# Cross-attention and block-quantized FFN on eight cores: another order of transfers and of every engine's program, twelve idle products in small groups

**Trace summary.** How to read it: one execution, slowest core, us unless ns; L and a number is a source line. 1 busy time by engine, 2 the same in 40 slices (tenths; PEclk the granted TensorE clock), 3 DMA queues, 4 the chain that set the end, 5 groups by cost and what they waited for, 6 DMA issues and landing times.

```text
span 159.0 us, 2005 instructions; the slowest of 8 cores (155.2 to 159.0 us)
## 1 busy us (share of the span) xinstructions
PE 133.0 (84%) x735; PEld 78.4 (49%) x743; DVE 116.4 (73%) x135; ACT 91.0 (57%) x139; POOL 45.4 (29%) x59
## 2 busy tenths in 40 slices
PE   2995889299995756976998579989999999999991
PEld 1345787199943246762533154444545434445540
DVE  4000993797999889449998999899999999965000
ACT  0005411203555948669699995998999582532811
POOL 7000110293481014307037306226040242220000
PEclk9999999955999995577899857999999999999999
DMA  5889999999927061000000960000161956869411
GB/s 155 227 254 310 323 287 347 288 355 343 334 108 268 2 212 52 0 2 0 4 0 0 147 257 0 4 0 0 28 112 68 152 134 117 184 113 216 122 66 66
DMA packets 22855, 22.49 MB, mean 141 GB/s; under 512 B 16366, under 2 KB 16750, under 8 KB 21950
## 3 DMA queue, kind: packets, MB, share of 16 engines
q1 hardware_dynamic: 22846, 22.37, 50.3%
HBM read 16.37 MB, written 2.10 MB: 116 GB/s over the span
## 4 chain that ended last, share of the span: by engine, by line
PE 32%; DVE 24%; DMA 15%; POOL 11%; issue 6%; SPq 6%; ACT 5%; DVEq 0%; POOLq 0%; ACTq 0%
DMA w_in<-in_w_fc 11%; PE proj_ps L893 8%; PE attn_ps L893 7%; PE attn_ps L791 7%; DVE q_raw L1060 5%; DVE q_top L1035 4%; POOL live L383 4%; DMA hqT<-h_val 4%; PE fc_ps L853 3%; PE turn_ps L722 3%; DVE h_top L1076 3%; DVE q_val L1070 3%; DVE q_top L1021 2%; POOL rstd L376 2%; SPq L238 2%
## 5 line engine op out<-in xcount | busy, mean ns | idle before, releaser
L853 PE MATMUL fc_ps<-wfcT,xqT 128*128 128x512 bf16 x122 | 32.7, 416 | 4.2 <-ACT fc_ps L562 2.0
L853 PEld LDWEIGHTS fc_ps<-wfcT,xqT 128*128 128x128 bf16 x128 | 13.1, 105 | 21.9 <-issue 8.8
L1085 DVE SCALAR_TENSOR_TENSOR h_val<-hid,h_val 128x2048 bf16<-128x2048 f32 (+1 forms) x9 | 18.4, 2049 | 1.8 <-POOL h_val L352 1.8
L574 ACT ACTIVATE hid<-fc_ps 128x1024 f32<-128x1024 f32 x16 | 16.3, 1023 | 5.2 <-PE fc_ps L853 5.2
L1060 DVE SCALAR_TENSOR_TENSOR q_raw<-w_in,q_mid 128x2048 bf16<-128x2048 f32 x8 | 18.3, 2288 | 1.2 <-POOL q_mid L339 1.2
L1035 DVE TENSOR_REDUCE q_top<-w_in 128x64 f32<-128x2048 f32 x7 | 16.0, 2279 | 4.1 <-DMA w_in<-in_w_fc 4.1
L722 PE MATMUL turn_ps<-identb,q_val 128*128 128x128 bf16 x160 | 14.3, 248 | 4.7 <-ACT wfcT L490 3.2
L1076 DVE TENSOR_REDUCE h_top<-hid 128x64 f32<-128x2048 f32 x8 | 18.1, 2279 | 0.0
L337 POOL TENSOR_SCALAR q_pow<-q_top 128x64 f32<-128x64 int16 x8 | 4.5, 557 | 45.9 <-DVE q_top L1035 30.3
L562 ACT ACTIVATE fc_ps<-bfc 128x1024 f32<-128x1024 f32 x16 | 16.4, 1034 | 1.1 <-PE fc_ps L810 1.1
L722 PEld LDWEIGHTS turn_ps<-identb,q_val 128*128 128x128 bf16 x160 | 12.7, 116 | 8.7 <-issue 4.5
(11 more groups left out here) (103 smaller groups left out, 201.8 us busy)
## 6 DMA issues: line engine op xcount, KB each, us to landing
w_in<-in_w_proj SPq DMA_DIRECT2D x4, 1024.0 KB, 6.5
w_in<-in_w_fc SPq DMA_DIRECT2D x3, 1024.0 KB, 20.3
xin<-in_x SPq DMA_DIRECT2D x2, 1024.0 KB, 15.6
out<-x SPq DMA_DIRECT2D x8, 256.0 KB, 2.6
w_in<-in_w_fc SPq DMA_DIRECT2D x4, 256.0 KB, 5.6
hid<-in_WkT SPq DMA_DIRECT2D x1, 1024.0 KB, 7.5
x<-in_WqN SPq DMA_DIRECT2D x1, 1024.0 KB, 12.3
x<-in_WvT SPq DMA_DIRECT2D x1, 1024.0 KB, 14.0
```

Source lines behind the costliest of these rows:

```text
L574: nc.scalar.activation(hid[T % HID_RING][:, u * HALF:(u + 1) * HALF], fc_ps[u][:, :], ACT.Gelu, scale=UNSCALE).then_inc(staged, 1)
L853: mm = nc.tensor.matmul(fc_ps[u][:, j * E:(j + 1) * E], xqT[:, T, c, :], wfcT[:, c, cols], start=False, stop=(c == KC - 1), skip_group_che ...
L1085: nc.vector.scalar_tensor_tensor(out=h_val[:, n % H_RING, b.start * BLK:b.stop * BLK].rearrange("p (b j) -> p b j", j=BLK), in0=hid[n % HI ...
```

**Old kernel.**

| what | before |
|---|---|
| time, median of 3 runs | 160.83 us (160.76 to 160.87) |
| the profiled execution | 160.79 us, span 159.0 us on its slowest core, no. 4 |
| TensorE (PE) busy | 133.0 us, 84% |
| VectorE (DVE) busy | 116.4 us, 73% |
| ScalarE (ACT) busy | 91.0 us, 57% |
| GpSimd (POOL) busy | 45.4 us, 29% |
| transfers | 22.49 MB, mean 141 GB/s |
| granted TensorE clock, mean of the cores | 0.870 to 0.935 |

**Reference program.**

```python
# x (4, 2048, 512); ctx (4, 77, 512); mask (4, 2048, 77): 0 = masked
def attention(query, kv, mask):          # one head of width 512, fp32
    q, k, v = query @ Wq.T + bq, kv @ Wk.T + bk, kv @ Wv.T + bv
    attn = where(mask == 0, -inf, (q @ k.T) / sqrt(512))
    return (softmax(attn) @ v) @ Wo.T + bo
def block_quant(v):                      # blocks of 32 along the last dimension
    scale = exp2(floor(log2(max(amax(abs(v)), 2**-126))) - 3)
    return round(v / scale) * scale
def lowprec_linear(x, w, b):
    return block_quant(x) @ block_quant(w).T + b
x = x + attention(layernorm(x), ctx, mask)
h = gelu(lowprec_linear(layernorm(x), w_fc, b_fc))     # 512 -> 2048, exact gelu
out = x + lowprec_linear(h, w_proj, b_proj)            # 2048 -> 512
```

**Modification.** Only the order of the steps is changed, on all engines and in the list of transfers, and the small groups of idle products: before, one group of 24 and two of 3; after, two groups of 2 ahead of the 24, and four of 2 among the first fp32 products. The orders in which blocks are quantized (QUANT), turned (UNITS) and the small products run (JOBS) change with it. No step is added or removed beside these products. The diff is cut after the middle of the lists of ScalarE, TensorE and VectorE.

```diff
--- before.py
+++ after.py
@@ -53,8 +53,8 @@
 
 
 QUANT = [
-    ("wfc", 0), ("wfc", 1), ("wfc", 2), ("wfc", 3), ("x", 0), ("wp", 0), ("x", 1), ("wp", 1), ("x", 2),
-    ("wp", 2), ("wp", 3), ("x", 3),
+    ("wfc", 0), ("wfc", 1), ("wfc", 2), ("wfc", 3), ("x", 0), ("wp", 0), ("wp", 1), ("x", 1), ("wp", 2),
+    ("wp", 3), ("x", 2), ("x", 3),
 ]
 PLACE = {job: i for i, job in enumerate(QUANT)}
 W_JOBS = [job for job in QUANT if job[0] != "x"]
@@ -64,8 +64,8 @@
 LAST = ALL_TILES - 1
 UNITS = [
     ("wfc", 0, 0), ("wfc", 0, 1), ("wfc", 1, 0), ("wfc", 1, 1), ("wfc", 2, 0), ("wfc", 2, 1), ("wfc", 3, 0),
-    ("wfc", 3, 1), ("x", 0, 0), ("wp", 0, 0), ("x", 1, 0), ("wp", 0, 1), ("wp", 1, 0), ("wp", 1, 1),
-    ("x", 2, 0), ("wp", 2, 0), ("wp", 2, 1), ("wp", 3, 0), ("wp", 3, 1), ("x", 3, 0), ("hid", 7, 0),
+    ("x", 0, 0), ("wfc", 3, 1), ("wp", 0, 0), ("wp", 0, 1), ("x", 1, 0), ("wp", 1, 0), ("wp", 1, 1),
+    ("wp", 2, 0), ("wp", 2, 1), ("wp", 3, 0), ("wp", 3, 1), ("x", 2, 0), ("x", 3, 0), ("hid", 7, 0),
     ("hid", 7, 1), ("hid", 7, 2),
 ]
 UNIT = {unit: k for k, unit in enumerate(UNITS)}
@@ -73,8 +73,8 @@
 
 
 JOBS = [
-    ("k", 0), ("k", 1), ("k", 2), ("xT0", 0), ("k", 3), ("xT0", 1), ("key_bias", 0), ("xT0", 2), ("keys", 0),
-    ("v", 0), ("key_mean", 0), ("xT0", 3), ("v", 1), ("v", 2), ("v", 3), ("xT1", 0), ("xT1", 1), ("xT1", 2),
+    ("k", 0), ("xT0", 0), ("xT0", 1), ("xT0", 2), ("k", 1), ("k", 2), ("k", 3), ("keys", 0), ("key_bias", 0),
+    ("key_mean", 0), ("xT0", 3), ("v", 0), ("v", 1), ("v", 2), ("v", 3), ("xT1", 0), ("xT1", 1), ("xT1", 2),
     ("xT1", 3),
 ]
 JOB = {job: j for j, job in enumerate(JOBS)}
@@ -291,28 +291,28 @@
                 for s in stored:
                     sp.wait_ge(s, 16 * (ALL_TILES // 2))
 
+            load("wk")
             load_part(0)
             load_part(1)
-            load("wk")
+            load("bias")
+            load_part(2)
             load("ctx")
             load("columns")
-            load_part(2)
             load_rows(0)
             load_part(3)
             load("wq")
+            load_weights(1)
+            load_weights(2)
+            load_rows(1)
             load("wv")
-            load_weights(1)
-            load_rows(1)
-            load("bias")
-            load("bo")
-            load_weights(2)
             load("wo")
             load_weights(3)
+            load("bo")
+            load_weights(4)
             load("bfc")
-            for n in range(4, 7):
+            for n in range(5, 8):
                 load_weights(n)
             flip(0)
-            load_weights(7)
             flip(1)
             store(0)
             flip(2)
@@ -321,8 +321,9 @@
             flip(4)
             store(2)
             flip(5)
+            store(3)
             flip(6)
-            for n in range(3, 8):
+            for n in range(4, 8):
                 store(n)
             last_stores()
 
@@ -415,26 +416,26 @@
 
             prepare()
             w_scale("wfc", 0)
+            rstd_1(0)
             w_scale("wfc", 1)
-            rstd_1(0)
+            mask_bias(0)
             rest_of_bias(0)
-            mask_bias(0)
             w_scale("wfc", 2)
             alive(0)
-            mask_bias(1)
             w_scale("wfc", 3)
             rstd_2(0)
+            mask_bias(1)
+            rstd_1(1)
             rstd_2(1)
-            rstd_1(1)
+            rest_of_bias(1)
             w_scale("wp", 0)
             alive(1)
             w_scale("wp", 1)
             h_scales(0)
+            w_scale("wp", 2)
             rstd_2(2)
-            rest_of_bias(1)
+            w_scale("wp", 3)
             h_scales(1)
-            w_scale("wp", 2)
-            w_scale("wp", 3)
             rstd_2(3)
             for n in range(2, 8):
                 h_scales(n)
@@ -585,105 +586,103 @@
                     act.wait_ge(const_ready, 1)
                 nc.scalar.activation(table[:, :], consts[:, 0:1], function)
 
+            job_away("k", 0)
             for n in range(0, 3):
+                job_away("xT0", n)
+            cut_bias(0)
+            set_table(ACT.Exp)
+            for n in range(1, 4):
                 job_away("k", n)
-            job_away("xT0", 0)
-            job_away("k", 3)
-            job_away("xT0", 1)
+            job_away("keys", 0)
             job_away("key_bias", 0)
-            job_away("xT0", 2)
-            job_away("keys", 0)
-            job_away("v", 0)
-            cut_bias(0)
             job_away("xT0", 3)
             turn_away("wfc", 0, 0)
-            for n in range(1, 4):
+            turn_away("wfc", 0, 1)
+            for n in range(0, 3):
                 job_away("v", n)
-            turn_away("wfc", 0, 1)
+            turn_away("wfc", 1, 0)
+            job_away("v", 3)
+            attn_seed(0, 0)
+            turn_away("wfc", 1, 1)
             exps(0)
-            attn_seed(0, 0)
-            turn_away("wfc", 1, 0)
+            job_away("xT1", 0)
+            cut_bias(1)
             probs_out(0)
-            turn_away("wfc", 1, 1)
-            job_away("xT1", 0)
+            job_away("xT1", 1)
             attn_seed(0, 1)
             attn_out(0, 0)
+            attn_out(0, 1)
             attn_seed(0, 2)
-            job_away("xT1", 1)
-            attn_out(0, 1)
+            job_away("xT1", 2)
             attn_seed(0, 3)
-            job_away("xT1", 2)
+            job_away("xT1", 3)
             attn_out(0, 2)
             attn_out(0, 3)
             normalize(0)
             turn_away("wfc", 2, 0)
-            job_away("xT1", 3)
             turn_away("wfc", 2, 1)
             turn_away("wfc", 3, 0)
-            turn_away("wfc", 3, 1)
             normalize(1)
             seed(0, 0)
             seed(0, 1)
-            attn_seed(1, 0)
-            set_table(ACT.Exp)
             turn_away("x", 0, 0)
+            turn_away("wfc", 3, 1)
             exps(1)
             gelu(0, 0)
-            gelu(0, 1)
+            turn_away("wp", 0, 0)
+            attn_seed(1, 0)
             probs_out(1)
             seed(1, 0)
             attn_seed(1, 1)
+            attn_out(1, 0)
+            attn_seed(1, 2)
+            gelu(0, 1)
+            cut_bias(2)
             seed(1, 1)
-            attn_out(1, 0)
-            cut_bias(1)
+            gelu(1, 0)
+            turn_away("wp", 0, 1)
+            seed(2, 0)
             attn_out(1, 1)
-            turn_away("wp", 0, 0)
-            attn_seed(1, 2)
-            gelu(1, 0)
+            turn_away("x", 1, 0)
+            attn_seed(1, 3)
             gelu(1, 1)
...
...
@@ -895,103 +895,103 @@
                 if HC // KC in quarters:
                     mm.then_inc(proj_done, 1)
 
+            warm(2)
+            warm(2)
             warm(24)
+            job("k", 0)
+            warm(2)
             for n in range(0, 3):
+                job("xT0", n)
+            warm(2)
+            warm(2)
+            for n in range(1, 4):
                 job("k", n)
-            job("xT0", 0)
-            job("k", 3)
-            job("xT0", 1)
+            turn("wfc", 0, 0)
+            job("keys", 0)
             job("key_bias", 0)
-            job("xT0", 2)
-            job("keys", 0)
+            job("key_mean", 0)
+            turn("wfc", 0, 1)
+            job("xT0", 3)
+            warm(2)
+            for n in range(0, 4):
+                scores(0, n)
             job("v", 0)
-            job("key_mean", 0)
-            job("xT0", 3)
-            warm(3)
-            warm(3)
-            scores(0, 0)
-            scores(0, 1)
-            job("v", 1)
-            scores(0, 2)
-            turn("wfc", 0, 0)
-            turn("wfc", 0, 1)
-            job("v", 2)
-            scores(0, 3)
-            job("v", 3)
             turn("wfc", 1, 0)
+            for n in range(1, 4):
+                job("v", n)
+            ready_bank(0, 0)
+            turn("wfc", 1, 1)
+            values()
             job("xT1", 0)
-            ready_bank(0, 0)
+            probs_turned(0)
             job("xT1", 1)
-            values()
-            turn("wfc", 1, 1)
+            ready_bank(1, 0)
+            attend(0, 0)
+            attend(0, 1)
             job("xT1", 2)
-            probs_turned(0)
-            attend(0, 0)
-            ready_bank(1, 0)
+            turn("wfc", 2, 0)
             job("xT1", 3)
-            for n in range(1, 4):
-                attend(0, n)
-            turn("wfc", 2, 0)
-            scores(1, 0)
+            attend(0, 2)
+            attend(0, 3)
+            for n in range(0, 3):
+                scores(1, n)
+            prime()
             turn("wfc", 2, 1)
             turn("wfc", 3, 0)
-            scores(1, 1)
-            turn("wfc", 3, 1)
-            scores(1, 2)
-            prime()
             scores(1, 3)
             turn("x", 0, 0)
             ready_bank(0, 1)
+            turn("wfc", 3, 1)
             fc(0, 0)
+            turn("wp", 0, 0)
             fc(0, 1)
             probs_turned(1)
-            turn("wp", 0, 0)
```

(162 more changed lines are left out.)

**Estimate beforehand.** Transfers were taken to bind the kernel up to about 28 us, VectorE and then TensorE from 80 us. Early attention's 1.5 us, plus 1, minus 1, gave 159.4 us, 8 times in 10 between 156.2 and 162.8 us.

**Outcome.** Faster: a run takes 5.5% less time than it did.

The changed kernel takes 154.69 us (median of 9 runs) against 160.96 us for the kernel before (median of 10); the comparison of the two gives 0.945 of the time before, with a 95% interval of 0.938 to 0.953. That ratio is lower than the ratio of the medians, 0.961, since it leaves out the executions in which the cores of one half of the chip lag behind the others at a lower clock: of the changed kernel it keeps two, of 151.53 and 152.79 us. It is faster by 5.5%, where 0.9% was forecast, and the median lies outside the forecast range of 156.2 to 162.8 us.

What follows compares the result with a forecast made beforehand.

Steps and rivals of the forecast that it cites:

- the first term of the sum: Early attention, ahead of the first fc product: the new order of transfers and steps should save 1.5 us.
- The second block would land about when the first had, and its maximum would be done early: Early transfers: w_fc block 2 there about when block 1 was (28.4 us), its maximum of 2.29 us done early.
- The first scores still start near 31 us: Early attention: keys run behind the first w_fc turn, using up 4 us of slack, yet scores start near 31 us.
- The middle gives 1 us and loses 1 us: Scores of group 1: pauses of 3.19 and 4.12 us give back 1 us; quantizing x 0 after them costs 1 us.
- Behind the first fc the gain is handed on, and the last stretch does not change: From the first fc product, full engines pass on the 1.5 us; the last 30 us, TensorE's product chain, stay unchanged.
- Some 4 us of slack ahead of the centring of the keys: Before the centring: keys start behind the w_fc turn at 24.7 us, not from 20.67 us, using up 4 us.
- the danger that the clock falls there: Before the keys: 32 products take 7 us, not 3.80, centring slips to 34 us, kernel about 162.5 us; slower overall 0.33.
- Six more idle products cost next to nothing: TensorE, early: six more idle products of 0.2 to 0.35 us each fall into early pauses.

Runs made afterwards that it cites:

- the first stage alone: Changed order only up to the layer norm statistics of tiles 2 and 3 (near 58 us), the rest as before: 157.11 us against 161.66 us, ratio 0.967.
- Middle and first stage together: Changed order and transfers up to the first fc product, the order of before behind it: 154.02 us against 161.66 us, ratio 0.951.

**Why the prediction was wrong.**

The forecast was 159.4 us, faster by 0.9%; the kernel is faster by 5.5%. The direction held, the size missed by a factor of six. The step that failed is the first term of the sum, 1.5 us for the early attention: the first stage alone gave 5.3 us.

**The main cause.** VectorE bounds this kernel: from the first fc product on it has hardly a pause (18.91 us busy of the 20 us from 100 to 120 us on the slowest core of the changed kernel), and the change gives it work to do in waits ahead of that product. In all six kernels run here whose early half is wholly or partly the changed one, VectorE needs 71.6 to 72.4 us in the mean from the first fc product to its last quantization (73.8 us before), and TensorE ends some 9 to 10 us later. So among these the time follows the start of the first fc, which the change moved from 69.9 to 64.5 us in the mean of the cores. The other two, with the late part alone changed, took 73.0 us on that way, and 80.0 us where ScalarE waited 8.41 us for a bias.

With the changed order up to the first fc product alone the kernel took 0.951 of the time before (0.947 to 0.955), against 0.945 (0.938 to 0.953) for the whole change; with the part behind it alone 0.991. In the first stage two edits are needed together: w_fc block 2 is requested ahead of the second x rows and wv, and its maximum stands ahead of the centring of the keys. With the transfers put back alone the kernel took 1.022 of the time before, as VectorE stood 8.16 us for block 2; with VectorE's and GpSimd's first lists put back alone 0.987, where VectorE stood idle for 3.39 us ahead of the centring on core 5. That these two edits would do without the rest of the first stage was not run. On core 1, which had nearly the same clock in both from 20 to 40 us (0.92 before, 0.95 after), the same stretch of VectorE's timeline before and after:

```profile
28.01 2.29 DVE L1035 TENSOR_REDUCE q_top<-w_in 128x64 f32<-128x2048 f32 x1 [3.22 <-DMA w_in<-in_w_fc]
30.21 0.47 DVE L1112 TENSOR_TENSOR keysT<-keysT,fc_ps 128x308 f32<-128x308 f32 x1
...
38.15 2.29 DVE L1035 TENSOR_REDUCE q_top<-w_in 128x64 f32<-128x2048 f32 x1 [2.96 <-DMA w_in<-in_w_fc]
...
41.18 0.90 DVE L1123 SCALAR_TENSOR_TENSOR sc<-attn_ps,rstd,mask_add 128x77 f32<-128x77 f32 x4
```

```profile
26.02 4.47 DVE L1036 TENSOR_REDUCE q_top<-w_in 128x64 f32<-128x2048 f32 x2
30.41 0.47 DVE L1113 TENSOR_TENSOR keysT<-keysT,fc_ps 128x308 f32<-128x308 f32 x1
...
36.07 0.90 DVE L1124 SCALAR_TENSOR_TENSOR sc<-attn_ps,rstd,mask_add 128x77 f32<-128x77 f32 x4
```

The centring starts no earlier, but block 2's maximum (2.29 us) is done by then without the wait of 2.96 us for the block, and the first scores are read right behind the quantization of block 1, 5.1 us earlier. Not every wait is filled: on the four cores that had a clock of 0.66 to 0.74 in that stretch after the change, VectorE still stands 3.1 to 4.1 us for TensorE ahead of the centring, with both maxima done.

That block 2 comes earlier when it is asked for earlier fits what the Trainium skill states in "DMA: Bandwidth & Descriptors", section "Queues, rings and completion order": on each transfer engine the descriptors are taken in ring order, though completions need not come in the order of issue. The trace agrees for this block: it ended VectorE's wait at 38.15 us on this core before, and after it was there when the first maximum ended, by about 28.3 us.

**Step by step.**

- *The second block would land about when the first had, and its maximum would be done early.* Right: both maxima run from 26.02 us without a gap on core 1, and so they do on seven of the eight cores.
- *The first scores still start near 31 us, so the early part gives 1.5 us.* The start indeed did not move (32.8 us before and 32.9 us after, in the mean of the cores), and the conclusion was wrong. The term was too small because it left out the stretch from the start of the scores to VectorE's reading of them, 7.9 us before and 4.0 us after. Two things filled it before: value products and turns between the score products, which now take 3.69 us on end at full clock, and block 2's maximum in VectorE's own list. They ended close together: VectorE waited for the score products 0.8 us in the mean (3.2 us on core 0), and on core 1, where they were done by 37.2 us, its list reached them at 41.2 us. So both had to go: with the score products moved together but VectorE's and GpSimd's first lists as before, the scores were read at 41.4 us in the mean, no earlier than before. With the whole change VectorE read them 3.9 us earlier in the mean (40.8 to 36.9 us). The changed order of the first stage alone gave 3.3%, 5.3 us: the first fc came 3.6 us earlier, and VectorE's way from there to its end took 72.0 us, not 73.8 us.
- *The middle gives 1 us and loses 1 us.* The loss was there, since x 0 is quantized for 2 us after the scores, but the gain was under-sized: the scores of group 1 are read up to 5.5 us earlier. Middle and first stage together had the first fc at 64.0 us against 66.3 us for the first stage alone, and 0.951 against 0.967 of the time.
- *Behind the first fc the gain is handed on, and the last stretch does not change.* Right in the main: 10.2 us from VectorE's end to TensorE's before, 10.0 us after. But the stretch ahead of it got 1.5 us shorter, for a reason not looked for: on cores 2, 3 and 5 before, VectorE still waited for ScalarE there (1.75 us at one normalization on core 5), and on these cores it took 75.5 to 75.8 us where the others took 72.5 to 73.0 us.
- *Some 4 us of slack ahead of the centring of the keys, and the danger that the clock falls there.* This was read from core 4, the slowest before, where the 32 key products took 3.80 us. That core was the exception: on core 5 before, the same products took 6.94 us at half clock, and after 3.77 us. The danger named as the other side, that the clock falls there and the kernel takes 162.5 us, was the state of most cores already: from 20 to 40 us five of eight cores had a granted clock of 0.63 to 0.66 before, and one of eight after. Where it came about after the change, on core 4, the 32 products took 7.05 us, the keys were centred at 32.5 us and the core's span was 151.7 us. The clock is not the main cause of the gain: on the cores at 0.63 to 0.74 in that stretch (six before, four after) the first fc started at 69.3 and 64.9 us in the mean, 4.4 us apart; on the cores above (two and four) at 71.9 and 64.0 us. What part it has is left open: before, the two cores at the higher clock were the later ones, and the latest of them, core 4, had 0.51 further on, from 60 to 70 us. The two levels are those that "TensorE: Matmul & The Clock Gate", Part 1, in the Trainium skill gives, 1.2 and 2.4 GHz, and it says that the slow spell at a kernel's start differs from run to run. Here the stretch at the lower level differs from core to core of one run, 0.50 and 1.00 from 25 to 35 us.
- *Six more idle products cost next to nothing.* No cost shows, and a small gain is open: with the idle products of before and everything else changed the kernel took 0.965 of the time before by the medians, with the new ones 0.961, and VectorE read the first scores at 36.5 and 36.9 us in the mean. But without the small groups 17 of 48 cores (eight in each of six executions) had a mean clock of 0.900 to 0.921 over the span, with them 5 of 96 had 0.921 or less. The two kernels were not measured side by side.

In one sentence: the forecast added up pauses on the slowest core and set the ones it took away against the ones it made, when the question was how much of VectorE's work would be done by the first fc product.

**What to carry to other kernels.**

When one engine is full from some point on and its time from there does not depend on the order, read a reordering as a question about the work which that engine has behind it at that point: a wait filled with a step that was due later counts, even where the step that waited starts no earlier. Check the condition in the trace, as one badly placed step behind that point cost 7 us here. A fill needs its data, so a transfer's place and the step that uses it are one edit; here putting either one back lost most or all of the gain. And read the marks on all the cores before a slack on one of them carries a term.

**What the runs showed of the hardware that was not expected.**

The eight cores of one execution, with one program and the same shapes, were granted quite different clocks in the same early stretch. In the changed kernel with the idle products of before, two cores had 0.50 and 1.00 from 25 to 35 us, and their first scores were read 7.8 us apart; the one at 0.50 was the slowest of the eight, 153.8 us against 145.9 us. The spans of the changed kernel spread from 147.9 to 153.6 us over the cores, where they spread from 155.2 to 159.0 us before. What tips a core to one side or the other stays open, and so does what the small groups of idle products do for it.
